# Writing the causal mask into PSUM with ScalarE instead of a TensorE matmul, for 24 of 32 masked steps of a batch

## The diff under test

In a slot whose next slot is masked (except slots at which a group begins, and slots 8 to 11), ScalarE writes the mask of both pairs into `st` after its two exps, with one activation for a pair (two heads, 128 columns each). TensorE then waits for that write instead of the exps, leaves its mask matmul out, and accumulates the first 128 score columns on what lies in the bank; the other score columns, where there are any, become a matmul of their own. The count of columns that places the max tiles leaves out the dropped mask columns.

```diff
--- before.py
+++ after.py
@@ -95,6 +95,7 @@
     place("pre", (18, 19, 20, 22), UPS[0])
     ATTN_SLOTS = (12, 17, 23, 24)
     NORM_SLOTS = ((7, 8, 9, 10), (26, 27, 28, 29))
+    BUSY_SLOTS = (8, 9, 10, 11)
     place("post", ATTN_SLOTS, ATTN_OUT)
     place("pre", (26, 27, 28, 29), UPS[1])
     place("post", (30, 31, 32, 34), LN2_T)
@@ -103,6 +104,16 @@
     place("pre", (43, 44, 46), V[:-1])
 
     place("att", (39, 40, 41, 42), W2_T)
+
+    def mask_ahead(slot):
+
+        qh, kb = steps[slot % NST]
+        return slot % NST > 0 and kb // QB == qh and slot not in BUSY_SLOTS
+
+    def masks_upto(step, pair):
+
+        rounds, slot = divmod(step, NSL)
+        return 2 * (rounds * sum(map(mask_ahead, range(NSL))) + sum(map(mask_ahead, range(slot)))) + pair + 1
 
     class Phase:
 
@@ -167,7 +178,7 @@
         qh, kb = steps[slot % NST]
         diagonal = kb // QB == qh
         width = NQ - (max(kb - qh * QB, 0) * P)
-        attention = GH * (width + diagonal * P) + 4 * width
+        attention = GH * (width + (diagonal and not mask_ahead(slot % NSL)) * P) + 4 * width
         task = {"down": 4 * KD * NQ, "up": 4 * NQ, "v": 4 * 2 * D, "w12": 4 * KO * D, "attn_out": 4 * 2 * KD * D,
                 "ffn": 4 * 2 * KD * D}
         tensor = attention + sum(task.get(entry[0], NQ) for _, entry in slot_tasks[slot % NSL])
@@ -310,7 +321,7 @@
                  "x_loaded x_half_loaded ones_row mod1_picked mod2_picked k_ones gate_loaded w1_loaded w2_loaded b2_loaded xr_loaded "
                  "split_step parts_stored b1_loaded "
                  "scratch_ready scalar_took vector_took max_scores max_taken m_final m_split_step m_loaded "
-                 "scores exped probs_used u_taken sums_loaded inv_ready inv_stored inv_loaded "
+                 "scores mask_put exped probs_used u_taken sums_loaded inv_ready inv_stored inv_loaded "
                  "attn_normed wo_gated x1_biased bias_summed bias_ready out_stored").split()
         s = {n: sem(n) for n in names}
         stack_loaded = [sem(f"stack_loaded{g}") for g in range(G)]
@@ -863,6 +874,13 @@
                         act.wait_ge(s["scores"], step * 2 + pair + 1)
                         nc.scalar.activation(prob[:, n % 2, 2 * pair:2 * pair + 2, q0:NQ],
                                              st[:, pair, :, q0:NQ], ACT.Exp, scale=SCALE).then_inc(s["exped"], 1)
+                    if mask_ahead((slot + 1) % NSL):
+                        next_q0 = steps[n + 1][1] * P - steps[n + 1][0] * NQ
+                        for pair in range(2):
+                            act.wait_ge(s["exped"], step * 2 + pair + 1 + 2)
+                            nc.scalar.activation(st[:, pair, :, next_q0:next_q0 + P],
+                                                 mask_kq[:].rearrange("p (o q) -> p o q", o=1).broadcast_to([P, 2, P]),
+                                                 ACT.Identity).then_inc(s["mask_put"], 1)
                     for kind, task in slot_tasks[slot]:
                         if kind == "att" or (kind == "pre" and pre) or (kind == "post" and post):
                             task_out(phase, b, task, b + {"pre": 1, "att": 0, "post": -1}[kind])
@@ -1336,15 +1354,26 @@
                 qh, kb = steps[n]
                 q0 = max(kb * P - qh * NQ, 0)
 
-                pe.wait_ge(s["exped"], (b * NSL + slot) * 2 + pair + 1)
+                if mask_ahead(slot):
+                    pe.wait_ge(s["mask_put"], masks_upto(b * NSL + slot, pair))
+                else:
+                    pe.wait_ge(s["exped"], (b * NSL + slot) * 2 + pair + 1)
                 for j in range(2):
                     h = g * GH + pair * 2 + j
                     diagonal = kb // QB == qh
+                    keys, queries = ks[:, h, kb * P:(kb + 1) * P], qs[:, h, qh * NQ + q0:(qh + 1) * NQ]
+                    if mask_ahead(slot):
+
+                        last = mm(st[:, pair, j, q0:q0 + P], keys, queries[:, 0:P], start=False, stop=True,
+                                  skip_group_check=True)
+                        if q0 + P < NQ:
+                            last = mm(st[:, pair, j, q0 + P:NQ], keys, queries[:, P:NQ - q0], start=True, stop=True,
+                                      skip_group_check=True)
+                        continue
                     if diagonal:
                         mm(st[:, pair, j, q0:q0 + P], ident_b[:], mask_kq[:],
                            start=True, stop=False, skip_group_check=True)
-                    last = mm(st[:, pair, j, q0:NQ], ks[:, h, kb * P:(kb + 1) * P],
-                              qs[:, h, qh * NQ + q0:(qh + 1) * NQ], start=not diagonal, stop=True,
+                    last = mm(st[:, pair, j, q0:NQ], keys, queries, start=not diagonal, stop=True,
                               skip_group_check=True)
                 last.then_inc(s["scores"], 1)
```

## What the kernel has to compute

```python
h = _layernorm(x, axis=-1) * (1 + ca) + sa
# attention: c_q = h @ W_dq; Q = c_q @ W_uq; c_kv = h @ W_dkv; K = c_kv @ W_uk; V = c_kv @ W_uv
scores = jnp.einsum('bqhd,bkhd->bhqk', Q, K) / math.sqrt(D_K)
causal = jnp.tril(jnp.ones((Sx, Sx), dtype=bool))
scores = jnp.where(causal, scores, -jnp.inf)
attn = jax.nn.softmax(scores, axis=-1)
out = jnp.einsum('bhqk,bkhd->bqhd', attn, V).reshape(Bx, Sx, N_HEADS * D_K)
x = x + ga * (out @ W_o)
h = _layernorm(x, axis=-1) * (1 + cb) + sb
h1 = jnp.einsum('gmh,goh->gmo', xg, W1) + b1[:, None, :]
h2 = jnp.einsum('gmo,gho->gmh', h1, W2) + b2[:, None, :]
```

## Baseline

| what | value |
|---|---|
| time, median of 3 (lowest to highest) | 1385.11 us (1384.63 to 1387.7) |
| the profiled execution: its time, its span | 1387.54 us, 1385.7 us |
| busy share of the span: TensorE matmul, VectorE, ScalarE, GpSimd | 95%, 73%, 59%, 23% |
| mean granted TensorE clock | 0.977 of full speed |
| chain that ended last, by engine | TensorE 68%, VectorE 15%, ScalarE 5%, DMA 5% |

### Its profile

One profiled execution on the slowest core, in us unless ns is written; L12 is line 12 of the kernel. 1 busy time (PEld: TensorE's weight loads), 2 busy tenths in 40 slices (PEclk: granted clock), 3 DMA queues, 4 the chain that ended last, 5 costly groups with the idle time before them and its releaser, 6 DMA issues.

```text
span 1385.7 us, 25020 instructions
## 1 busy us (share of the span) xinstructions
PE 1310.2 (95%) x8776; PEld 640.7 (46%) x8776; DVE 1015.8 (73%) x3141; ACT 821.0 (59%) x1226; POOL 323.3 (23%) x309
## 2 busy tenths in 40 slices
PE   6889989999999999999999999999999999999996
PEld 4234435443554445444554435544455444544455
DVE  4877777877787768867778768777688777868724
ACT  4147654757556576566566675475764666645760
POOL 1300600136001450026201360013600154010203
PEclk9689999999999999999999999999999999999999
DMA  4680586309662376605754085621966137551141
GB/s 118 146 138 32 103 161 134 96 31 169 143 123 59 77 140 137 139 32 113 149 149 114 9 168 127 156 65 51 164 129 136 46 85 147 117 114 32 19 126 43
DMA packets 100492, 146.80 MB, mean 106 GB/s; under 512 B 18067, under 2 KB 55635, under 8 KB 100367
## 3 DMA queue, kind: packets, MB, share of 16 engines
q1 hardware_dynamic: 100367, 145.20, 48.7%
HBM read 101.26 MB, written 34.62 MB: 98 GB/s over the span
## 4 chain that ended last, share of the span: by engine, by line
PE 68%; DVE 15%; ACT 5%; DMA 5%; issue 4%; SPq 2%; POOL 1%; ACTq 0%; DVEq 0%; POOLq 0%
PE u L1362 15%; PE sm L1329 15%; PE st L1346 12%; DVE sm L969 5%; PE sm L1256 4%; PE sm L1298 4%; PE sm L1303 4%; PE sm L1277 3%; DVE mx L973 3%; PE st L1344 3%; PE sm L1251 2%; PE sm L1245 2%; ACT xn L841 2%; DVE stats L936 2%; PE sm L1260 1%
## 5 line engine op out<-in xcount | busy, mean ns | idle before, releaser
L864 ACT ACTIVATE prob<-st 128x1024 f32<-128x1024 f32 (+3 forms) x768 | 584.8, 811 | 314.9 <-PE st L1346 311.8
L969 DVE CUSTOM_DVE_ANT_0 sm<-sm,mask_qk 128x128 f32<-128x128 f32 x992 | 465.3, 513 | 154.3 <-PE sm L1329 150.5
L1329 PE MATMUL sm<-ks,qs 96*128 96x512 bf16 (+3 forms) x1536 | 451.1, 337 | 17.8 <-DVE mx L969 6.2
L1346 PE MATMUL st<-qs,ks 99*128 99x512 bf16 (+3 forms) x1536 | 409.1, 329 | 1.8 <-ACT prob L864 1.1
L973 DVE TENSOR_REDUCE mx<-sm 128x1 f32<-128x512 f32 (+2 forms) x534 | 346.4, 683 | 59.1 <-PE sm L1329 56.4
L1362 PE MATMUL u<-prob,vs 128*32 128x512 f32 (+3 forms) x3072 | 328.2, 501 | 8.7 <-ACT us L852 8.3
L1329 PEld LDWEIGHTS sm<-ks,qs 96*128 96x128 bf16 x1536 | 140.5, 98 | 276.3 <-issue 71.1
L1344 PE MATMUL st<-mask_kq,ident_b 128*128 128x128 bf16 x1024 | 205.5, 221 | 13.8 <-DMA qs<-mrow 8.4
L1346 PEld LDWEIGHTS st<-qs,ks 99*128 99x128 bf16 x1536 | 148.6, 99 | 121.3 <-ACT prob L864 20.2
L695 POOL TENSOR_TENSOR rstd<-var,half 128x8 f32<-128x8 f32 x14 | 23.0, 1642 | 577.0 <-DVE var L953 577.0
L969 DVE DVE_READ_ACCUMULATOR2_ANT mx<- 128x1 f32 x992 | 137.9, 139 | 0.1
(11 more groups left out here) (144 smaller groups left out, 1016.2 us busy)
## 6 DMA issues: line engine op xcount, KB each, us to landing
qs<-parts_scratch SPq DMA_DIRECT2D x186, 128.0 KB, 4.7
ks<-parts_scratch SPq DMA_DIRECT2D x186, 128.0 KB, 7.3
parts_scratch<-parts SPq DMA_DIRECT2D x30, 768.0 KB, 4.0
w<-L_ffn_W_dram SPq DMA_DIRECT2D x16, 1024.0 KB, 5.4
uc<-us SPq DMA_DIRECT2D x124, 64.0 KB, 2.4
xa<-L_attn_x_dram SPq DMA_DIRECT2D x7, 1024.0 KB, 5.7
w<-L_attn_x_dram SPq DMA_DIRECT2D x7, 1024.0 KB, 5.9
w<-inv_scratch SPq DMA_DIRECT2D x14, 512.0 KB
```

The lines of the kernel that those rows point to most:

```text
L864: nc.scalar.activation(prob[:, n % 2, 2 * pair:2 * pair + 2, q0:NQ], st[:, pair, :, q0:NQ], ACT.Exp, scale=SCALE).then_inc(s["exped"], 1)
L969: last = nc.vector.tensor_tensor_reduce(out=scores, in0=scores, in1=mask_qk[:, NQ - w:NQ], scale=1.0, scalar=LOWEST, op0=ALU.add, op1=ALU. ...
L1329: last = mm(bank[:, j * w:(j + 1) * w], qs[0:ROWS, h, qb * P:(qb + 1) * P], ks[0:ROWS, h, k0:k0 + w], start=not masked, stop=True, skip_gr ...
L1346: last = mm(st[:, pair, j, q0:NQ], ks[:, h, kb * P:(kb + 1) * P], qs[:, h, qh * NQ + q0:(qh + 1) * NQ], start=not diagonal, stop=True, ski ...
```

## A guess before measuring

The prediction took TensorE as the bound, with VectorE close behind; 28 us kept less 13 us lost gave 15 us gained, at 1370 us. It predicted 1369 us, range 1350 to 1389 us.

## On the chip

The edit saved 0.59% of the run time.

The changed kernel takes 1379.45 us (median of five, 1373.32 to 1382.06) against 1386.66 us for the kernel before in the same comparison. The ratio is 0.9941, with a 95% interval of 0.9916 to 0.9965, so it is faster by 8.2 us (4.9 to 11.6 us).

The account below looks back on a forecast made before the run.

Parts of the forecast that it names:

- the forecast's sum: Whole kernel: 28 us kept on the chain less 13 us lost to waits, 15 us gained, at 1370 us.
- A dropped mask matmul is worth 0.055 us, 42 us in all: TensorE: 768 of 1024 mask matmuls go away; pipelined, they truly cost about 0.055 us each, 42 us in all.
- 68% of it is on the path, 28 us: TensorE's share of the chain, 68%, keeps 28 of 42 us; the rest turns into waits for VectorE.
- Splitting the scores costs nothing: Score matmuls on TensorE: splitting adds an instruction but no columns, and weight loads hide; counted as nothing.
- ScalarE has the time for 146 us of mask writes: ScalarE: 384 added 128x256 activations, 146 us, raise it from 59% to about 70% busy, not the bound.
- The wait for the write costs 13 us: TensorE reaching masked scores early: 0.4 us lost in one of six of the 192 steps, 13 us.
- The count of columns: Placement of the max tiles: the prediction has no term for it.
- The forecast's way to the slower side: Pair 0 waits for both exps and a mask write; half of 192 steps stall 0.4 us: 1395 us; slower 0.18.

## Review

### Why the prediction was wrong about half of the gain

The change made the kernel faster because TensorE drops 768 mask matmuls. The gain is 8.2 us and not the 16 us forecast (1369 us; the forecast's sum, 15 us, gives 1370), because a part of the change that the forecast left out, the new count of TensorE columns, moved max tiles (the scores for the row maxima of the next group of heads) into slots where VectorE is busy. With only that count put back, the changed kernel took 1369.05 us, a ratio of 0.9887 to the kernel before against 0.9941.

In terms of the sum, each from a ratio to the kernel before: the 24 masks left out and nothing put in their place, with the tiles in their old places, 22.6 us gained; ScalarE's mask writes and TensorE's wait for them, about 7 us lost; the new places of the max tiles, another 7.5 us lost. Together 8.2 us. The intervals of the last two are several us wide, and the price of the places depends on the kernel: 5.1 us on the kernel before, 2.9 us where no masks are made at all.

That the forecast's sum (28 less 13, so 15 us) meets the 15.7 us gained with the tiles in their old places is luck: both of its terms were too large, by 5 and by 6 us, and the two misses cancelled.

- **A dropped mask matmul is worth 0.055 us, 42 us in all.** This held for TensorE's own time. A batch is 48 steps, or slots, here counted from 0. Slots 14, 15, 20, 32 and 44 became 0.24 us shorter when their masks were simply left out, 0.06 us for each of four.
- **68% of it is on the path, 28 us.** Mis-sized: leaving the masks out with nothing in their place gained 22.6 us (19.0 to 26.3), 54%. The chain's share by engine was the wrong tool. It says how much of the chain TensorE makes up now, and not how soon VectorE or ScalarE takes over when TensorE gets shorter. In batches 2 to 7, which held about 32 us of the dropped matmuls, TensorE's matmul rows show 8.6 us of waiting for VectorE before and 16.6 us with the masks left out, and 17.5 and 22.0 us for ScalarE. So VectorE's maxima took the largest share that the waits show: slot 46 became 0.35 us longer as slot 45 became 0.24 us shorter, and slot 6 0.24 us longer behind slots 0 to 3, which became 0.5 us shorter together. What kept the rest is not shown slot by slot.
- **Splitting the scores costs nothing.** Held: with the masks left out, a batch, without the three slots that vary from batch to batch, takes 148.41 us with whole and 148.47 us with split matmuls.
- **ScalarE has the time for 146 us of mask writes.** Held: they took 134 us, and 140 us of such writes into a tile that nobody reads left the time unchanged (ratio 0.9889 against 0.9890). Only in the last batch did they lengthen slots, by 1.2 us in slots 43 to 46.
- **The wait for the write costs 13 us.** The mechanism was right and the size too large: about 7 us, once with the tiles in their old places (ratio 0.9837 with no masks, 0.9887 with ScalarE's) and once in the new ones (0.9889 with the writes put into another tile, 0.9941 with TensorE waiting for them). The reading behind it was faulty. The forecast took a weight load's 0.84 us of idle time, ended by ScalarE, for TensorE waiting. But the weight loader and the matmuls have records of their own, and in that moment the matmuls of `u` ran:

```profile
641.81 1.06 PE L1362 MATMUL u<-prob,vs 128*32 128x512 f32 x8
...
642.81 0.10 PEld L1344 LDWEIGHTS st<-mask_kq,ident_b 128*128 128x128 bf16 x1 [0.84 <-ACT prob L864]
```

  These are lines of the kernel before. By its records `u` was busy until 642.87, so there was no wait to lengthen by 0.4 us. In the same place the changed kernel's matmul waited 0.21 us:

```profile
632.22 0.69 ACT L881 ACTIVATE st<-mask_kq 128x256 f32<-128x256 bf16 x2
...
632.66 0.10 PEld L1367 LDWEIGHTS st<-qs,ks 99*128 99x128 bf16 x1 [1.11 <-ACT st L881]
632.67 0.23 PE L1367 MATMUL st<-qs,ks 99*128 99x128 bf16 x1 [0.21 <-ACT st L881]
```

- **The count of columns.** The forecast put nothing down for it and gave no reason, and this is the step that failed. The one changed line of `columns` moves max tiles between slots, since a slot with fewer TensorE columns is given fewer of them. Applied alone to the kernel before, it cost 5.1 us (2.9 to 7.3). Slot 5 went from 3 max tiles to 4 while VectorE had a reciprocal and the norm's statistics to do, and grew by 1.02 us (1.14 us in the changed kernel, where the fourth tile waited 0.97 us for VectorE to free a bank and the next scores stood behind it); slots 0 to 7 lost 1.3 us a batch, and slots 20 to 26 won 1.1 us. The placement takes 1000 columns off slot 5 for this work, which at 0.055 us per 128 columns stands for 0.43 us, an estimate; the reciprocal and the two statistics took 1.69 us in the trace.

The forecast's way to the slower side, half of the 192 steps stalled by 0.4 us, came about in few of them. Against the same kernel with its writes put into a tile that nobody reads, only slots 21 and 33 lost such an amount in batches 2 to 7, 0.66 and 0.43 us a batch taken together with the slot behind each. In the last batch, which has no tasks of a next batch to cover the wait, slots 43 to 46 lost 0.54, 0.46, 0.35 and 0.23 us. There the four slots took 10.0 us with ScalarE's masks and 7.7 us in the kernel before, so the change lost time there, as this rival said. No kernel was run in which each pair's mask is written right behind its own exp, which would let the first pair's scores start sooner.

### What to carry to other kernels

Take the value of a removed instruction from the slots it sits in, and ask for each one what ends its next wait; the engine's share of the chain over the whole kernel overstated it here (68% against 54%). A wait for another engine costs most where no other work covers it, here in the last batch. When a change also touches a cost model that places other work, forecast and measure that part by itself: one line of bookkeeping here gave away nearly half of the gain. An idle time in a weight load's row is no idle time of TensorE until the matmul rows show a gap too.

### What the runs showed of the hardware

ScalarE's 128x256 mask write took 394 ns into PSUM as float32 and 423 ns into SBUF as bf16. The Trainium skill (ScalarE: Activation LUTs, section Step-by-step: what each stage is for) calls PSUM the faster destination; the two runs agree, though the type differs too.

TensorE's granted clock fell for a few us behind a wait of 1.16 us in some batches, and in others it did not. In slot 29, `u` waits for ScalarE's copy for 1.16 us in each of batches 2 to 7. In batch 2 of the kernel before the granted clock stayed at 1.00 behind it, in batch 3 it averaged 0.54, near the lower of its two levels of 2.4 and 1.2 GHz (busy us, then clock, DMA share):

```profile
329.10:331.50 2.40, 2.38 (x13) 0.84 (x14) 0.62 (x2) 1.77 (x3) 2.32 (x3) 1.00 1.00 168
491.70:495.40 3.70, 3.66 (x11) 0.99 (x12) 0.62 (x2) 1.73 (x2) 2.88 (x3) 0.54 1.06 172
```

The slot took 4.55 us in the one and 6.20 us in the other. Another part varies too: at the start of the fourth group of heads in the first batch TensorE waited 4.88 us for a DMA in the trace of the kernel before and 1.73 us in that of the changed kernel, and between 1.6 and 5.3 us in the others. Both can account for several us from one execution to the next, but no run here isolates either as the cause of the changed kernel's spread of 1373 to 1382 us.
